# Cross-attention with a mixture-of-experts layer: three PSUM banks shared by row-maximum products and small operations

## The chip, the cores and the metric
One core of a Trainium2 chip runs the whole kernel. The metric is device microseconds of one execution; the time given is the median of several runs. Engines: PE (TensorE), DVE (VectorE), ACT (ScalarE), POOL (GpSimd), SP (SyncE, which issues transfers).

## What is computed
The reference, cut to what matters here:

```python
q = layernorm(x); k = v = ctx                        # x: 4 x 256 x 128, ctx: 4 x 512 x 128, 16 heads of 8
energy = einsum('nqhd,nkhd->nhqk', q, k)
energy = where(mask == 0, -1e20, energy)
attn = softmax(energy / sqrt(8), axis=3)
x = x + einsum('nhqk,nkhd->nqhd', attn, v).reshape(...) @ W_out.T + b_out
xt = layernorm(x)                                    # then a shared MLP and 8 experts, top 2 by softmax of xt @ gate.T
x = x + sum_e mlp_e(xt) * combine[:, e] + mlp_shared(xt)
```

## The kernel before
The attention runs as 16 steps n (four batches b of four head groups g, four heads each). A step has four positions u = 0 to 3. In each position PE computes the scores of 128 keys for the step's four heads and 256 queries into two of PSUM's banks 0 to 3 (`scores`, L1153), adds the mask by an identity matmul (`masked`, L1167), and ACT takes the exponential of both banks in one instruction (L488). The scores contract over 51 rows, so two row halves of the array work side by side: heads of group half c=0 on the first 64 rows, c=1 on the rest.

The exponential needs the row maximum beforehand. A second product of the same queries and keys, turned the other way (`max_scores`, L1116, 512 columns, one bank each), is reduced by DVE (`row_max`, L819). Each position does the two products (c=0 and c=1) of the tile that lies seven positions ahead (`LOOK`). From tile 7 on they alternate between banks 4 and 5 (`MAXB`, `MAXB + 1`), and each waits at L1113 until DVE has reduced the one two places before. Below, the products made by a step are called m0 to m7, two per position. When all maxima of the next step are there (m1), POOL splits them into three bf16 parts (`shift_parts`, L655 to L661), PE turns them (`shift`, L1069) and ACT copies them into the stacked queries (L425).

The values products of step n-1 (`values`, L1182, 16 matmuls at a time over all 128 rows) stand in u=0 and u=1; `transpose_out` (L1191) comes ahead of u=3, and DVE normalises (`normalize`, L828 and L832) behind the reductions of u=3.

Small operations share bank 7 (`MISC`), one after the other: `turn` (L1061, read by ACT at L418) turns half a batch of queries, `shift`, `oT` (L1073), `wout` (L1079, read by DVE in `residual`), `xT` (L1083, read at L451), `gate` (L1089, read by DVE at L843) and `cwT`. `misc_ops` says at which position each is done, "a" before and "b" behind the values. Each waits (`misc_free`) until the one before has been read. All engines run their instructions in the order written out here; a wait holds all that stands behind it on its engine. Behind the steps comes the expert stage, three matmuls per product (L1197).

Of the kernel before, what the change touches and what calls it, by code (L numbers as in the profile page):

```python
# [21 lines left out]
BF16 = mybir.dt.bfloat16  # L22
# [7 lines left out]
P = 128  # L30
B, SQ, D, SK = 4, 256, 128, 512
HEADS, DH = 16, 8
GH = 4
# [77 lines left out]
def build(nc, x, ctxT, ctx, mask, maskT, wo, bo, gateT, gbias, ffn, cst, idb, outT, comb):  # L111
    with ExitStack() as st:
# [32 lines left out]
        junk = sb("junk", [P, QT, SK], BF16)  # L145
# [6 lines left out]
        oT = sb("oT", [P, SQ])  # L152
# [4 lines left out]
        xhat = [sb(f"xhat{i}", [P, QT, D]) for i in range(2)]  # L157
        mhalf = sb("mhalf", [P, QT])
# [38 lines left out]

        def max_bank(n, w, c):

            tile = KT * n + w  # L200
            return (2 if tile < LOOK and tile % 2 else MAXB) + c
# [58 lines left out]
        def misc_ops(n, u, place):  # L260
            b, g = divmod(n, GROUPS)
            at = (g, u, place)
            ops = []
            if (u, place) == (1 if n else 2, "b") and n + 1 < STEPS:
                ops.append(("shift", n + 1))
            if b + 1 < B:
                ops += {(1, 3, "b"): [("turn", 2 * b + 2)], (3, 3, "a"): [("turn", 2 * b + 3)]}.get(at, [])
            if b:
                ops += {(1, 0, "a"): [("oT", b - 1)], (1, 1, "a"): [("wout", b - 1)], (2, 0, "b"): [("xT", b - 1)],
                        (2, 3, "a"): [("gate", b - 1)]}.get(at, [])  # L270
            if (n, u, place) == CWT0:
                ops.append(("cwT", 0))
            return ops
# [15 lines left out]
        misc_at = {op: i for i, op in enumerate(misc_all)}  # L289

# [103 lines left out]
        def _(act):  # L394
# [19 lines left out]
            def q_copy(i, pairs=PAIRS // 2):  # L414
                act.wait_ge(misc_written, misc_at["turn", i] + 1)
                b, half = divmod(i, 2)
                first = PAIRS // 2 * half
                nc.scalar.copy(q_st[b][:, first:first + pairs, :].rearrange("p r q -> p (r q)"),  # L418
                               ps[:, MISC, 0:P * pairs].bitcast(BF16)).then_inc(q_ok, 1)

            def shift_rows(n):

                b, g = divmod(n, GROUPS)
                act.wait_ge(misc_written, misc_at["shift", n] + 1)
                nc.scalar.copy(q_st[b][:, 2 * g:2 * g + 2, :].rearrange("p r q -> p (r q)"),  # L425
                               ps[:, MISC, 0:SQ].bitcast(BF16)).then_inc(shift_ok, 1)
# [7 lines left out]
            def oT_copy(b):  # L434
                act.wait_ge(misc_written, misc_at["oT", b] + 1)
                nc.scalar.copy(oT[:], ps[:, MISC, 0:SQ]).then_inc(oT_ok, 1)

            def cwT_copy(h):
                act.wait_ge(misc_written, misc_at["cwT", h] + 1)
                if h:  # L440
                    act.wait_ge(comb_out, 16 * h)
                nc.scalar.copy(cwT[:], ps[0:E * HT, MISC, 0:P]).then_inc(cwT_ok, 1)
# [5 lines left out]
            def x_copy(b):  # L448
                act.wait_ge(misc_written, misc_at["xT", b] + 1)
                c = slice(SQ * b, SQ * (b + 1))  # L450
                nc.scalar.copy(xn2[:, c], ps[:, MISC, 0:SQ]).then_inc(xn2_ok, 1)  # L451
                if b == B - 1:
                    nc.scalar.copy(xn2_p[0][:, c], ps[:, MISC, 0:SQ]).then_inc(xh_ok, 1)
# [309 lines left out]
        def _(dve):  # L763
# [40 lines left out]
            def row_max(n, w, groups=range(CG)):  # L804
# [9 lines left out]
                for c in groups:  # L814
# [4 lines left out]
                    V.tensor_tensor_reduce(out=junk[:, c, :], in0=ps[:, max_bank(n, w, c), :], in1=mask_b[:, QT * b + t, :],  # L819
# [15 lines left out]
            def residual(b):  # L835
                dve.wait_ge(misc_written, misc_at["wout", b] + 1)
                dve.wait_ge(xb_ok, b + 1)
                V.tensor_tensor(x1[:, QT * b:QT * (b + 1), :], ps[:, MISC, 0:SQ].rearrange("p (t d) -> p t d", t=QT),
                                xs[:, QT * b:QT * (b + 1), :], ALU.add).then_inc(x1_ok, 1)

            def gate_copy(b):
                dve.wait_ge(misc_written, misc_at["gate", b] + 1)
                V.tensor_copy(lg[:, QT * b:QT * (b + 1), :],  # L843
                              ps[:, MISC, 0:QT * E].rearrange("p (t e) -> p t e", e=E)).then_inc(lg_ok, 1)
# [189 lines left out]
        def _(pe):  # L1034
# [4 lines left out]
            def misc_free(k):  # L1039

                if k:
                    what, i = misc_all[k - 1]
                    pe.wait_ge(READ[what], i + 1)
                    if (what, i) == ("xT", B - 1):
                        pe.wait_ge(xl_ok, B)

            def misc_op(what, i):
                misc_free(misc_at[what, i])
                out = ps[:, MISC, :]
                if what == "turn":  # L1050
# [7 lines left out]
                    for k in range(PAIRS):  # L1058
                        r, t = divmod(k, QT)
                        bank = PVB if i == 0 and r >= 2 else MISC  # L1060
# [35 lines left out]
            def max_scores(n, w, groups=range(CG)):  # L1096
# [12 lines left out]
                for c in groups:  # L1109
                    r = CG * tile + c  # L1110
                    ring = CG * (2 if tile < LOOK else 1)
                    if r >= ring:
                        pe.wait_ge(max_taken, r - ring + 1)  # L1113
# [5 lines left out]
                    ins.then_inc(max_scored, 1)  # L1119

# [128 lines left out]
            for n in range(STEPS):  # L1249
                for u in range(KT):  # L1250
                    if (n, u) == (STEPS - 1, 0):
                        pe.wait_ge(max_taken, QT * GH * STEPS)
# [8 lines left out]
                    if n == 0 and u < TURN_AT:  # L1261
                        fill(3)
                    for c in range(CG):
                        if KT * n + u + LOOK < TILES:
                            max_scores(*divmod(KT * n + u + LOOK, KT), [c])
# [6 lines left out]
                    for op in misc_ops(n, u, "a"):  # L1272
                        misc_op(*op)
                    if u in VALUES_AT and n:
# [21 lines left out]
            def down(v):  # L1296
# [3 lines left out]
                if v == half_units(1)[0]:  # L1300
                    misc_free(len(misc_all))
# [78 lines left out]
```

## Time and profile before
| | us |
|---|---|
| median of 3 runs | 217.41 (217.29 to 217.44) |
| the profiled execution | 217.2 |
| its span | 215.4 |
| PE busy | 200.5 (93%) |
| DVE busy | 164.0 (76%) |
| ACT busy | 144.9 (67%) |
| POOL busy | 131.6 (61%) |
| TensorE clock granted, mean | 0.997 |

The span is what lies between the first and the last instruction; 1.8 us lie around it. PE is at the full clock all along, so its rows can be compared across stages. A row's duration on PE includes the way through the array: the distance of two starts tells what an operation costs those behind it.

### The profile page before, as it was taken

How to read it: one execution, taken by the hardware profiler on the slowest of the kernel's cores; microseconds unless marked ns; L12 is line 12 of the kernel's file. 1: busy time of each engine (PE TensorE's matmuls, PEld its weight loads, DVE VectorE, ACT ScalarE, POOL GpSimd, SP SyncE). 2: the span in 40 equal slices, each digit the busy share in tenths (PEclk: the TensorE clock that was granted, in tenths of full speed). 3: DMA queues.
4: the chain of work that ended last, by engine and by line, in shares of the span. 5: the costliest groups of instructions: out<-in, count | busy, mean ns of one | idle time of the engine just before them, and what ended most of it. 6: DMA issues, size and time to landing. Idle time of an engine off the chain costs nothing.

```text
span 215.4 us, 5606 instructions
## 1 busy us (share of the span) xinstructions
PE 200.5 (93%) x2166; PEld 126.2 (59%) x2166; DVE 164.0 (76%) x420; ACT 144.9 (67%) x181; POOL 131.6 (61%) x219
## 2 busy tenths in 40 slices
PE   1899999999999999999999999999989999999993
PEld 1564445454555544554544455788868888888871
DVE  4999988988798888987889901578986648667673
ACT  4672679888788787878877868468545455656541
POOL 6067997789797967936415800587804756567740
PEclk9999999999999999999999999999999999999998
DMA  5744995634017320040000003311005421422003
GB/s 168 252 99 102 279 319 166 174 78 166 3 36 235 100 76 3 0 125 6 3 0 3 0 6 108 113 52 49 2 6 148 166 53 34 142 76 68 0 0 97
DMA packets 14858, 18.91 MB, mean 88 GB/s; under 512 B 1456, under 2 KB 9456, under 8 KB 14832
## 3 DMA queue, kind: packets, MB, share of 16 engines
q1 hardware_dynamic: 14224, 18.17, 28.2%
q10 hardware_dynamic: 608, 0.39, 0.7%
q8 instruction: 17, 0.28, 0.6%
q14 instruction: 9, 0.07, 0.1%
HBM read 14.59 MB, written 0.56 MB: 70 GB/s over the span
## 4 chain that ended last, share of the span: by engine, by line
PE 68%; DVE 21%; issue 4%; ACT 3%; DMA 2%; POOL 0%; DVEq 0%; ACTq 0%
PE ps L1197 28%; PE ps L1182 15%; DVE junk L819 13%; PE ps L1116 8%; PE ps L1167 4%; PE ps L1153 4%; PE ps L1069 2%; DMA vN<-in_ctx 2%; PE ps L1061 2%; DVE g_p L983 1%; PE ps L1079 1%; DVE prob L978 1%; DVE k_st L983 1%; PE ps L1089 1%; PE ps L1073 1%
## 5 line engine op out<-in xcount | busy, mean ns | idle before, releaser
L819 DVE CUSTOM_DVE_ANT_0 junk<-ps,mask_b 128x512 bf16<-128x512 f32 x128 | 82.5, 687 | 11.9 <-PE ps L1116 11.5
L488 ACT ACTIVATE prob<-ps 128x1024 f32<-128x1024 f32 x64 | 65.5, 1026 | 21.5 <-PE ps L1167 21.4
L751 POOL TENSOR_TENSOR prob<-prob 128x512 f32<-128x512 f32 x32 | 44.5, 1412 | 38.2 <-ACT prob L506 28.5
L1116 PE MATMUL ps<-k_st,q_st 51*64 51x512 bf16 x256 | 43.0, 392 | 5.0 <-ACT q_st L418 0.8
L1197 PE MATMUL ps<-xn_p,w_p 128*128 128x512 f32 x168 | 42.8, 398 | 0.0
L1153 PE MATMUL ps<-q_st,k_st 51*64 51x256 bf16 x512 | 42.0, 278 | 0.0
L1197 PEld LDWEIGHTS ps<-xn_p,w_p 128*128 128x128 f32 x168 | 30.8, 188 | 6.9 <-issue 0.4
L1182 PE MATMUL ps<-prob,v_st 128*32 128x256 f32 x512 | 34.1, 385 | 0.2 <-ACT prob L488 0.2
L1116 PEld LDWEIGHTS ps<-k_st,q_st 51*64 51x64 bf16 x256 | 13.8, 104 | 25.1 <-issue 11.5
L506 ACT ACTIVATE prob<-ps 128x1024 f32<-128x1024 f32 x17 | 17.5, 1028 | 16.2 <-PE ps L1197 14.3
L1167 PE MATMUL ps<-mask_t,identb 64*64 64x512 bf16 x128 | 24.7, 377 | 0.0
L1167 PE MATMUL ps<-mask_s,identb 64*64 64x512 bf16 x128 | 24.7, 378 | 0.0
L1182 PEld LDWEIGHTS ps<-prob,v_st 128*32 128x32 f32 x512 | 13.4, 109 | 14.6 <-ACT prob L488 6.2
L655 POOL CAST q_wide<-rmax 128x8 bf16<-128x8 f32 x16 | 5.6, 352 | 19.9 <-DVE rmax L819 19.9
L1153 PEld LDWEIGHTS ps<-q_st,k_st 51*64 51x64 bf16 x512 | 16.3, 105 | 1.7 <-issue 1.3
L978 DVE TENSOR_TENSOR ps<-prob,ps 128x1024 f32<-128x1024 f32 x11 | 13.5, 1227 | 3.1 <-POOL prob L751 2.7
L1222 PE MATMUL ps<-identb 128*128 128x256 bf16 x48 | 8.8, 323 | 4.6 <-DMA identb<-in_idb 4.6
L1167 PEld LDWEIGHTS ps<-mask_s,identb 64*64 64x64 bf16 x128 | 12.6, 106 | 0.0
L1167 PEld LDWEIGHTS ps<-mask_t,identb 64*64 64x64 bf16 x128 | 12.4, 106 | 0.0
L1197 PE MATMUL ps<-xn_p,k_st 128*128 128x512 f32 x48 | 12.1, 395 | 0.0
L1197 PE MATMUL ps<-k_st,w_p 128*128 128x512 f32 x42 | 11.1, 400 | 0.8 <-DVE k_st L983 0.8
L983 DVE TENSOR_TENSOR k_st<-ps,k_st 128x1024 fp32r<-128x1024 f32 x5 | 6.1, 1224 | 6.9 <-ACT k_st L513 6.9
(139 smaller groups left out, 334.9 us busy)
## 6 DMA issues: line engine op xcount, KB each, us to landing
prob<-comb_dram SPq DMA_DIRECT2D x16, 256.0 KB, 3.3
w_raw<-in_ffn SPq DMA_DIRECT2D x9, 384.0 KB, 4.1
k_st<-k_part SPq DMA_DIRECT2D x36, 64.0 KB
mask_i<-in_mask SPq DMA_DIRECT2D x4, 512.0 KB, 4.7
mask_ti<-in_maskT SPq DMA_DIRECT2D x4, 512.0 KB, 6.1
mask_s<-mask_t SPq DMA_DIRECT2D x8, 128.0 KB, 2.8
vN<-in_ctx SPq DMA_DIRECT2D x1, 768.0 KB, 8.1
kT<-in_ctxT SPq DMA_DIRECT2D x1, 512.0 KB, 8.9
```

The costliest lines, as they stand in the source:

```text
L488: nc.scalar.activation(prob[n % 2][:, u].rearrange("p j q -> p (j q)"), ps[:, bank:bank + 2, :].rearrange("p a q -> p (a q)"), ACT.Exp, sc ...
L506: nc.scalar.activation(sil[v % 2], ps[:, H1(v):H1(v) + MT, :].rearrange("p m t -> p (m t)"), ACT.Silu).then_inc(sil_ok, 1)
L751: G.tensor_tensor(own, own, cb[k % 3], ALU.mult).then_inc(scaled_ok, 1)
L819: V.tensor_tensor_reduce(out=junk[:, c, :], in0=ps[:, max_bank(n, w, c), :], in1=mask_b[:, QT * b + t, :], scale=1.0, scalar=LOWEST, op0=A ...
L978: V.tensor_tensor(product(v), sil[v % 2], ps[:, bank:bank + MT, :].rearrange("p m t -> p (m t)"), ALU.mult).then_inc(gat_ok, 1)
L983: V.tensor_tensor(g_p[v % 2][1].rearrange("p m t -> p (m t)"), product(v), g_p[v % 2][0].bitcast(F32).rearrange("p m t -> p (m t)"), ALU.s ...
L1116: ins = T.matmul(ps[half:half + RG, max_bank(n, w, c), :], rows(q_st, b, c)[:, 2 * g + i, P * t + half:P * t + half + RG], rows(k_st, b, c ...
L1153: T.matmul(ps[half:half + RG, 2 * (u % 2) + c, SQ * i:SQ * (i + 1)], rows(k_st, b, c)[:, 2 * g + i, P * u + half:P * u + half + RG], rows( ...
L1167: ins = T.matmul(ps[half:half + RG, 2 * (u % 2) + c, :].rearrange("p (i q) -> p i q", i=2), identb[RG * c:RG * (c + 1), 0, RG * c:RG * (c ...
L1182: ins = T.matmul(ps[32 * j:32 * j + 32, PVB, 0:SQ], v_st[:, n % GROUPS, u, j, :], prob[n % 2][:, u, j, :], start=(u == 0), stop=(u == KT - 1),
L1197: ins = T.matmul(ps[:, bank, :], lhs[a], rhs[b], start=start and k == 0, stop=stop and k == 2, skip_group_check=True)
L1222: T.matmul(ps[:, PVB, 0:2 * P], identb[:, 0, :], identb[:].rearrange("p a b -> p (a b)"), start=True, stop=True)
```

## The change
Banks 7, 4 and 5 become one ring (`RING`). All products from tile 7 on and all small operations take its banks in turn, in the order in which PE does them; `home` holds the bank of each, `earlier` the operation whose reader it has to wait for, three places before. In the last step all small operations use bank 7 again.

`units` divides a position's products: those done beside the scores (`own`) and those done behind the small operations "a" and in front of the values (`ahead`). In u=1 of every step one product, the first of the next position, is done ahead, in odd steps one in u=0 too. By these functions an even step makes m0, m1 in u=0, m2, m3 and then m4 in u=1, m5 in u=2, m6, m7 in u=3; an odd one m0, m1 and then m2 in u=0, m3 and then m4 in u=1, m5 in u=2, m6, m7 in u=3. DVE's own order stays as it was, but `junk` has three parts.

The second `turn` of a batch moves from (3, 3, "a") to (3, 2, "b"), and `gate` from (2, 3, "a") to (2, 2, "b"), both now right ahead of the output transposes. `oT` has no tile of its own any more: it lies in `xhat[1]`. The readers L418, L425, L436, L442, L451, L453, L838 and L843 read bank `home[...]` in place of bank 7 (left out below where only that changes).

```diff
@@ -142,19 +142,19 @@
         q_st = [sb(f"q_st{b}", [P, PAIRS, SQ], BF16) for b in range(B)]
         v_st = sb("v_st", [P, GROUPS, KT, GH, 32])
-        junk = sb("junk", [P, QT, SK], BF16)
+        junk = sb("junk", [P, 3, SK], BF16)
         rmax = sb("rmax", [P, 2, QT * GH])
         s_rest = sb("s_rest", [P, QT * GH])
...
         rsum = sb("rsum", [P, QT, GH])
         o_nat = sb("o_nat", [P, QT, HEADS, DH])
-        oT = sb("oT", [P, SQ])
         stat = [sb(f"stat{i}", [P, QT, 6]) for i in range(2)]
         mv = [sb(f"mv{i}", [P, QT, 2]) for i in range(2)]
...
         rstd = [sb(f"rstd{i}", [P, QT]) for i in range(2)]
         xhat = [sb(f"xhat{i}", [P, QT, D]) for i in range(2)]
+        oT = xhat[1][:].rearrange("p t d -> p (t d)")
         mhalf = sb("mhalf", [P, QT])
         x1 = xs
@@ -195,10 +195,24 @@
         H3 = [2, 4]
+        RING = [MISC, MAXB, MAXB + 1]
+        def sooner(n, u):
+            return u == 1 or (u == 0 and n % 2 == 1)
+        def units(n, u):
+            first = CG * (KT * n + u + LOOK)
+            mine = range(first + sooner(n, u - 1), first + CG + sooner(n, u))
+            return [[r for r in mine if r < CG * TILES and (r < first + CG) == now] for now in (True, False)]
         def max_bank(n, w, c):
             tile = KT * n + w
-            return (2 if tile < LOOK and tile % 2 else MAXB) + c
+            if tile < LOOK:
+                return (2 if tile % 2 else MAXB) + c
+            return home["max", CG * tile + c]
         def rows(st, b, c):
@@ -264,10 +278,10 @@
                 ops.append(("shift", n + 1))
             if b + 1 < B:
-                ops += {(1, 3, "b"): [("turn", 2 * b + 2)], (3, 3, "a"): [("turn", 2 * b + 3)]}.get(at, [])
+                ops += {(1, 3, "b"): [("turn", 2 * b + 2)], (3, 2, "b"): [("turn", 2 * b + 3)]}.get(at, [])
             if b:
                 ops += {(1, 0, "a"): [("oT", b - 1)], (1, 1, "a"): [("wout", b - 1)], (2, 0, "b"): [("xT", b - 1)],
-                        (2, 3, "a"): [("gate", b - 1)]}.get(at, [])
+                        (2, 2, "b"): [("gate", b - 1)]}.get(at, [])
             if (n, u, place) == CWT0:
                 ops.append(("cwT", 0))
@@ -287,6 +301,27 @@
         misc_all += [(w, B - 1) for w in ("oT", "wout", "xT", "gate")] + [("cwT", 1)]
         misc_at = {op: i for i, op in enumerate(misc_all)}
+        home, earlier = {}, {}
+        holder = {MISC: None, MAXB: ("max", CG * (LOOK - 1)), MAXB + 1: ("max", CG * LOOK - 1)}
+        def settle(op, bank):
+            home[op], earlier[op], holder[bank] = bank, holder[bank], op
+        for op in misc_all[:3]:
+            settle(op, MISC)
+        places = 0
+        for n in range(STEPS):
+            for u in range(KT):
+                own, ahead = units(n, u)
+                ahead = [("max", r) for r in ahead]
+                for op in [("max", r) for r in own] + misc_ops(n, u, "a") + ahead + misc_ops(n, u, "b"):
+                    settle(op, RING[places % len(RING)] if n < STEPS - 1 else MISC)
+                    places += 1
+        for op in misc_all[-5:]:
+            settle(op, MISC)
         block = st.enter_context(nc.Block())
@@ -416,14 +451,14 @@
                 first = PAIRS // 2 * half
                 nc.scalar.copy(q_st[b][:, first:first + pairs, :].rearrange("p r q -> p (r q)"),
-                               ps[:, MISC, 0:P * pairs].bitcast(BF16)).then_inc(q_ok, 1)
+                               ps[:, home["turn", i], 0:P * pairs].bitcast(BF16)).then_inc(q_ok, 1)
             def shift_rows(n):
...
                 act.wait_ge(misc_written, misc_at["shift", n] + 1)
                 nc.scalar.copy(q_st[b][:, 2 * g:2 * g + 2, :].rearrange("p r q -> p (r q)"),
-                               ps[:, MISC, 0:SQ].bitcast(BF16)).then_inc(shift_ok, 1)
+                               ps[:, home["shift", n], 0:SQ].bitcast(BF16)).then_inc(shift_ok, 1)
             def pv_copy(n):
...
@@ -816,7 +851,7 @@
                         dve.wait_ge(max_taken, CG * (GH * n + w - 1) + c + 1)
                     col = GH * t + CG * i + c
-                    V.tensor_tensor_reduce(out=junk[:, c, :], in0=ps[:, max_bank(n, w, c), :], in1=mask_b[:, QT * b + t, :],
+                    V.tensor_tensor_reduce(out=junk[:, (CG * tile + c) % 3, :], in0=ps[:, max_bank(n, w, c), :], in1=mask_b[:, QT * b + t, :],
                                            scale=1.0, scalar=LOWEST, op0=ALU.add, op1=ALU.max,
                                            accum_out=rmax[:, n % 2, col:col + 1]).then_inc(max_taken, 1)
...
@@ -1036,17 +1071,19 @@
             READ = {"turn": q_ok, "shift": shift_ok, "oT": oT_ok, "wout": x1_ok, "xT": xn2_ok, "gate": lg_ok, "cwT": cwT_ok}
-            def misc_free(k):
-
-                if k:
-                    what, i = misc_all[k - 1]
+            READ["max"] = max_taken
+            def taken(op):
+                if op:
+                    what, i = op
                     pe.wait_ge(READ[what], i + 1)
-                    if (what, i) == ("xT", B - 1):
+                    if op == ("xT", B - 1):
                         pe.wait_ge(xl_ok, B)
             def misc_op(what, i):
-                misc_free(misc_at[what, i])
-                out = ps[:, MISC, :]
+                taken(earlier[what, i])
+                out = ps[:, home[what, i], :]
                 if what == "turn":
                     b, half = divmod(i, 2)
@@ -1057,7 +1094,7 @@
                     for k in range(PAIRS):
                         r, t = divmod(k, QT)
-                        bank = PVB if i == 0 and r >= 2 else MISC
+                        bank = PVB if i == 0 and r >= 2 else home[what, i]
                         ins = T.transpose(ps[:, bank, RG * k:RG * (k + 1)].bitcast(BF16), wide[:, t, PAIRS // 2 * half + r],
                                           identb[:, 0, :])
@@ -1108,15 +1145,20 @@
                 for c in groups:
                     r = CG * tile + c
-                    ring = CG * (2 if tile < LOOK else 1)
-                    if r >= ring:
-                        pe.wait_ge(max_taken, r - ring + 1)
+                    if tile >= LOOK:
+                        taken(earlier["max", r])
+                    elif r >= 2 * CG:
+                        pe.wait_ge(max_taken, r - 2 * CG + 1)
                     for part in range(CG):
                         half = RG * part
...
                                        rows(k_st, b, c)[:, 2 * g + i, :], start=True, stop=True, skip_group_check=True)
                     ins.then_inc(max_scored, 1)
+            def max_unit(r):
+                tile, c = divmod(r, CG)
+                max_scores(*divmod(tile, KT), [c])
             def turn_k0(i):
@@ -1249,7 +1291,8 @@
                 for u in range(KT):
                     if (n, u) == (STEPS - 1, 0):
-                        pe.wait_ge(max_taken, QT * GH * STEPS)
+                        taken(holder[MAXB])
+                        taken(holder[MAXB + 1])
                         h1(0)
                     if u == TURN_AT and n:
@@ -1260,9 +1303,10 @@
                     if n == 0 and u < TURN_AT:
                         fill(3)
+                    own, ahead = units(n, u)
                     for c in range(CG):
-                        if KT * n + u + LOOK < TILES:
-                            max_scores(*divmod(KT * n + u + LOOK, KT), [c])
+                        if c < len(own):
+                            max_unit(own[c])
                         if (n, u) != (0, 0):
                             scores(n, u, 1 - c)
@@ -1271,6 +1315,8 @@
                     for op in misc_ops(n, u, "a"):
                         misc_op(*op)
+                    for r in ahead:
+                        max_unit(r)
                     if u in VALUES_AT and n:
                         values(n - 1, VALUES_AT[u])
@@ -1298,7 +1344,7 @@
                     pe.wait_ge(on_ok, STEPS)
                 if v == half_units(1)[0]:
-                    misc_free(len(misc_all))
+                    taken(holder[MISC])
                 for m in range(MT):
                     pe.wait_ge(*low_ready(v, m))
```

## Rows read from the trace of the kernel before
**Rows 1.** The page, part 1: busy time, share of the span, instructions, by engine.
```profile
PE 200.5 (93%) x2166; PEld 126.2 (59%) x2166; DVE 164.0 (76%) x420; ACT 144.9 (67%) x181; POOL 131.6 (61%) x219
```
**Rows 2.** Waits, 27 to 118 us: who waited for whom, us in total, times, longest.
```profile
DVE junk L819 <- PE ps L1116: 11.4, 20, 0.9
...
PEld ps L1116 <- DVE rmax L819: 6.4, 17, 0.4
```
**Rows 3.** Timeline, PE, step 8, u=2: start us, us, line, shapes, count.
```profile
78.69 0.40 PE L1116 MATMUL ps<-k_st,q_st 51*64 51x512 bf16 x2
78.70 0.51 PE L1153 MATMUL ps<-q_st,k_st 51*64 51x256 bf16 x6
78.94 0.38 PE L1116 MATMUL ps<-k_st,q_st 51*64 51x512 bf16 x2
...
79.15 0.38 PE L1167 MATMUL ps<-mask_t,identb 64*64 64x512 bf16 x1
...
79.47 0.44 PE L1191 MATMUL ps<-cs,pv_sb 128*128 128x128 f32 x2
```
**Rows 4.** Timeline, PE, step 8, u=3 and step 9, u=0.
```profile
79.99 0.40 PE L1116 MATMUL ps<-k_st,q_st 51*64 51x512 bf16 x2
...
80.51 0.40 PE L1116 MATMUL ps<-k_st,q_st 51*64 51x512 bf16 x2
...
80.75 0.38 PE L1167 MATMUL ps<-mask_s,identb 64*64 64x512 bf16 x1
...
81.28 0.40 PE L1116 MATMUL ps<-k_st,q_st 51*64 51x512 bf16 x2
...
81.80 0.40 PE L1116 MATMUL ps<-k_st,q_st 51*64 51x512 bf16 x2
```
**Rows 5.** The chain that ended last, merged: start us, us, what (turning; oT's transposes).
```profile
74.33 0.55 PE ps L1061 x8
...
82.43 0.37 PE ps L1073 x2
```
**Rows 6.** Timeline, DVE, steps 8 and 9: reductions, then the normalisation, the next reduction.
```profile
79.14 0.69 DVE L819 CUSTOM_DVE_ANT_0 junk<-ps,mask_b 128x512 bf16<-128x512 f32 x1 [0.69 <-PE ps L1116]
...
79.76 0.69 DVE L819 CUSTOM_DVE_ANT_0 junk<-ps,mask_b 128x512 bf16<-128x512 f32 x1
...
81.66 0.20 DVE L828 RECIPROCAL rsum<-ps 128x8 f32<-128x8 f32 x1
81.89 0.22 DVE L832 TENSOR_TENSOR o_nat<-ps,rsum 128x64 f32<-128x64 f32 x1
82.03 0.68 DVE L819 CUSTOM_DVE_ANT_0 junk<-ps,mask_b 128x512 bf16<-128x512 f32 x1
```
**Rows 7.** Timeline, PE, step 14, u=1, a position without products.
```profile
120.06 0.42 PE L1153 MATMUL ps<-q_st,k_st 51*64 51x256 bf16 x8
120.30 0.38 PE L1167 MATMUL ps<-mask_s,identb 64*64 64x512 bf16 x1
```
**Rows 8.** Timeline, PE, step 0: a lone product, then a full-array matmul.
```profile
20.12 0.40 PE L1116 MATMUL ps<-k_st,q_st 51*64 51x512 bf16 x2
20.46 0.39 PE L1222 MATMUL ps<-identb 128*128 128x256 bf16 x2
```
**Rows 9.** Timeline, ACT: exponential and turning's copy (step 7); exponential of step 8, u=3.
```profile
74.39 1.02 ACT L488 ACTIVATE prob<-ps 128x1024 f32<-128x1024 f32 x1 [0.58 <-PE ps L1167]
75.31 1.01 ACT L418 COPY q_st<-ps 128x1024 bf16<-128x1024 bf16 x1
...
81.20 1.02 ACT L488 ACTIVATE prob<-ps 128x1024 f32<-128x1024 f32 x1 [0.58 <-PE ps L1167]
```
**Rows 10.** Timeline, POOL, step 7: first and last of the shift's four operations.
```profile
69.88 0.62 POOL L655 CAST q_wide<-rmax 128x8 bf16<-128x8 f32 x1 [0.83 <-DVE rmax L819]
...
71.15 0.23 POOL L661 TENSOR_TENSOR q_wide<-s_rest,q_wide 128x8 bf16<-128x8 f32 x1
```
**Rows 11.** Timeline, PE, step 7: the shift's transposes.
```profile
71.56 0.40 PE L1069 MATMUL ps<-identb,q_wide 128*128 128x128 bf16 x4
```

More of the change, by code:

```diff
@@ L435, in oT_copy @@
                 act.wait_ge(misc_written, misc_at["oT", b] + 1)
-                nc.scalar.copy(oT[:], ps[:, MISC, 0:SQ]).then_inc(oT_ok, 1)
+                nc.scalar.copy(oT, ps[:, home["oT", b], 0:SQ]).then_inc(oT_ok, 1)
             def cwT_copy(h):
@@ L441, in cwT_copy @@
                     act.wait_ge(comb_out, 16 * h)
-                nc.scalar.copy(cwT[:], ps[0:E * HT, MISC, 0:P]).then_inc(cwT_ok, 1)
+                nc.scalar.copy(cwT[:], ps[0:E * HT, home["cwT", h], 0:P]).then_inc(cwT_ok, 1)
             def route_exp(h):
@@ L450, in x_copy @@
                 c = slice(SQ * b, SQ * (b + 1))
-                nc.scalar.copy(xn2[:, c], ps[:, MISC, 0:SQ]).then_inc(xn2_ok, 1)
+                nc.scalar.copy(xn2[:, c], ps[:, home["xT", b], 0:SQ]).then_inc(xn2_ok, 1)
                 if b == B - 1:
-                    nc.scalar.copy(xn2_p[0][:, c], ps[:, MISC, 0:SQ]).then_inc(xh_ok, 1)
+                    nc.scalar.copy(xn2_p[0][:, c], ps[:, home["xT", b], 0:SQ]).then_inc(xh_ok, 1)
             def w_high(e):
@@ L837, in residual @@
                 dve.wait_ge(xb_ok, b + 1)
-                V.tensor_tensor(x1[:, QT * b:QT * (b + 1), :], ps[:, MISC, 0:SQ].rearrange("p (t d) -> p t d", t=QT),
+                V.tensor_tensor(x1[:, QT * b:QT * (b + 1), :], ps[:, home["wout", b], 0:SQ].rearrange("p (t d) -> p t d", t=QT),
                                 xs[:, QT * b:QT * (b + 1), :], ALU.add).then_inc(x1_ok, 1)
@@ L843, in gate_copy @@
                 V.tensor_copy(lg[:, QT * b:QT * (b + 1), :],
-                              ps[:, MISC, 0:QT * E].rearrange("p (t e) -> p t e", e=E)).then_inc(lg_ok, 1)
+                              ps[:, home["gate", b], 0:QT * E].rearrange("p (t e) -> p t e", e=E)).then_inc(lg_ok, 1)
             def misc_use(what, i):
```

## The prediction
> **What bounds the kernel now.** I read the page's busy times first: PE is busy for 93% of the span, DVE for 76% [rows 1]. So the change can give back only what PE loses, and cost only what it adds to PE's order or makes PE wait for. Next the waits between 27 and 118 us, where the steps with both products run [rows 2]: DVE's row maxima (L819) sit idle 11.4 us for want of a product, and PE's product (L1116) is held 6.4 us in 17 places for want of a free bank. Both at once mean that DVE starves in one part of a step and PE in another. The timeline shows where. A position u is one exponential's worth of work; m0 to m7 are the eight products of a step, two per position.
>
> In an unhindered position (here u=2 of step 8), the two products start 0.25 us apart, the masks at 0.46, and what follows at 0.78 [rows 3]. At u=3 and the next step's u=0 it is otherwise [rows 4]: from the output transposes (79.47) to the first product 0.52 us, where such a pair of fp32 transposes takes 0.37 [rows 5]: 0.15 lost. The second product comes 0.52 after the first, not 0.25: 0.27 lost. From the masks to the next product 0.53 (80.75 to 81.28), where a slot is 0.21: 0.32 lost. Then 0.27 again. On DVE these same microseconds are full (a reduction each 0.62 us), while it had been idle 0.69 before 79.14 [rows 6].
>
> **What the third bank takes away.** With three banks, m6 and m7 of u=3 find banks that were read long ago. The 0.15 + 0.27 = 0.42 us of u=3 goes in steps 1 to 13: 13 x 0.42 = 5.5 us. At u=0, old waits of 0.32 + 0.27 = 0.59 stand only where no turning or gate lay between; five such boundaries (2 to 3, 4 to 5, 8 to 9, 12 to 13, 13 to 14): 2.9 us. Steps 0 and 1 are left out: DVE is nearly full there. I take no change, bounded by -0.5 (PE's leads grow) and +0.5 (two positions of that wait at 0.25).
>
> **What the move of second turning and gate brings.** Masks are followed by a full-array operation after 0.32 us (79.15 to 79.47, rows 3), by another 64-row slot after 0.21. Beside the transposes, each moved operation saves one such passage: 3 turnings and 3 gates, 6 x 0.11 = 0.7 us. The gate's reader on DVE (L843) follows the reductions of u=2 and finds DVE idle; no queue of SP or POOL is passed. The new home of oT in xhat costs nothing: between its last reader (the xT transposes) and the next oT lie three steps.
>
> **What products in front of the values cost.** Today a product runs beside scores of the other half of the rows: a position without products takes 0.56 us (0.24 to the masks [rows 7], and 0.32 as in rows 3) against 0.78, so two products side by side cost 0.22. Alone, a product takes a whole slot: 0.21 after masks, and 0.34 between two full-array operations (20.12 to 20.46) [rows 8]. By code: step n even puts m4 after the masks of u=1, with m2 and m3 in the position: 0.21 each in steps 2, 4 to 12: 1.3 us. Steps 3, 7, 11 put m2 behind u=0 (0.21 each, 0.6); their m4 comes with only m3 before it, the halves carry three slots each, and it is free. Steps 5, 9, 13 put m2 behind oT and m4 behind wout, alone between full-array work: 2 x 0.33 x 3 = 2.0 us. Sum 3.9. A position that holds only its second product stays at 0.78: the second half still has product, scores and mask. Bounds: 0 for the free ones, 0.21 each (1 us in all) if they don't overlap.
>
> **What the ring makes PE wait for.** The ring gives each operation the bank of the one three places before; a shift, turning, oT, wout, xT or gate takes a place as well. Let u=3 start at 0; DVE starts m6 at 0.45 (78.69 to 79.14, rows 3 and 6) and m7 at 1.06; a bank is written again 0.75 after its reduction began (79.76 to 80.51) or, for the first product of a position, 0.85 (79.14 to 79.99); I take 0.75 for m1 and 0.80 for m0 and m2.
> - m1 of the next step gets m6's bank: 0.45 + 0.75 = 1.20, PE is there at 0.67 + 0.24 = 0.91. Wait 0.29 in steps 3, 5, 7, 9, 11, 13, 14: 2.0 us. Behind a first turning it gets m7's bank: 1.82 against 1.56, 0.26 in steps 2, 6, 10: 0.8 us.
> - m2 behind u=0 in steps 3, 7, 11 gets m7's bank: 1.86 against 1.64: 0.7 us.
> - m0 of steps 4, 8, 12 gets the second turning's bank. ACT does its copy (L418) after the exponential of u=2, which begins 0.45 after the masks (80.75 to 81.20, rows 4 and 9); the copy begins 0.92 later and takes 1.01 [rows 9]; with 0.1 for the signal it is free 2.48 after the masks. PE is back after 0.32 (passage), 0.55 (turning) [rows 5], 0.37 (transposes) and 0.67 (u=3), 1.91. Wait 0.57 x 3 = 1.7 us. Behind PE nothing else can go; the exponentials queue after that copy, but are wanted later.
> - Steps 5, 9, 13: oT needs the last group normalised. DVE ends m7 at 1.67, and normalisation ends about 0.52 later (81.66 to 82.11 and the signal, rows 6): 2.19. PE is there at 1.75 (m1 at 1.20, masks 0.23 on, passage 0.32): 0.44. This path from u=3 to oT is the old one; so the old 0.59 becomes 0.29 + 0.44. Then m2 needs m0's bank, and DVE starts m0 only at 2.04 (81.66 to 82.03): free at 2.84, PE there at 2.56: 0.28. Together 0.72 x 3 = 2.2 us. Queued behind m2 are the values, so all of it counts.
> Sum of new waits 7.4 us.
>
> **Sum:** -5.5 - 2.9 - 0.7 + 3.9 + 7.4 = +2.2, rounded down to +2.1 for the copies of the start. The profiled execution took 217.2 us (span 215.4), 0.2 below the median 217.41. What PE loses by step 14 reaches the end, since the expert stage is one chain of PE work. So the median goes to 219.5.
>
> **A rule of the skill against the trace.** In the unhindered position six score matmuls start ahead of the second product, of which two stand behind it in the program (78.70 x6 before 78.94), so a blocked instruction of one row half is passed by the other half's [rows 3]. That is why I take positions with one product at 0.78. The Trainium skill, TensorE: Matmul & The Clock Gate, section The mechanism, says that matmuls start and end strictly in program order and only weight loads are pulled ahead; by that the sum would be that of the rival below. The trace speaks against it here by those two matmuls.
>
> **Rivals.**
> A, faster: the waits for banks do not come about. Price: without those of m1 and m2 (2.0 + 0.8 + 0.7) the time is 216.0; without any of the 7.4, 212.1. It decides from 5.3 us of waits downwards. For it: DVE had 11.4 us of idle time to draw on [rows 2]. Against it: m6 can't be read sooner than PE makes it, and from there on m1, oT and m0 go by DVE's 0.62 per reduction.
> B, strict order: in 13 positions with only m5 and 3 with only m3 the first half's scores begin at 0.35, so masks 0.10 late; in steps 3, 7, 11 also m4 adds 0.31: 1.6 + 0.9 = +2.5, giving 222.0.
> C, the shift comes late: in step 7 POOL's four operations behind the maxima end at 71.38 and PE's shift begins at 71.56 [rows 10, 11], 0.18 us of slack. In the new order m1's reduction ends at 3.27 after u=3 (m0 at 2.04, two of 0.62), POOL begins 0.07 later and takes 1.50 as it does here (69.88 to 71.38), 4.84, against a shift at 4.96 in steps 3 and 7. If every shift were 0.3 late, 13 x 0.3 = +3.9: 223.4.
> D, no change: new waits of 5.3 us just pay for the old ones: 217.4.
>
> **How the numbers follow.** Forecast (218.3 to 220.7) 0.50; A 0.25; D 0.10; B 0.08; C 0.07. A comparison of this kernel can tell about 0.2% (0.4 us) from no change. Faster is A, 0.25; within is D, 0.10; slower is the rest, 0.65. The range starts at A's mild form, 216.0, which leaves out about 0.12 of A, and ends at B's 222.2, which leaves out C.
>
> **What the profile after would show.** Right: u=3 with products 0.25 apart straight after the transposes; at u=0 the second product some 0.5 after the first; PE idle before the first product of steps 4, 8, 12 until ACT's L418; oT waiting for L832; lone products with 0.21 to 0.34 each; a batch (four steps) about 1 us longer than today. Wrong: u=0 with products 0.25 apart (A), masks 0.56 into a position with one product (B), or the shift transposes waiting on POOL (C). If DVE reads a bank's product sooner than 0.45 after PE starts it, or frees it sooner than 0.75, the sum falls by each such wait.

## The result and the profile after

| kernel | median us | ratio to before, 95% interval |
|---|---|---|
| before | 217.43 (217.29 to 217.61) | |
| changed | 220.20 (220.07 to 221.22) | 1.0133 [1.0111, 1.0155] |

The change costs 2.8 us; 2.1 were forecast. The profiled execution of the changed kernel took 221.22 us, 1.0 more than its median, and its span is 4.0 us longer than before. Not all of that is the change. These are the same stretch of the start in both kernels (us, busy time by engine, granted clock, DMA), the changed one first:

```profile
10.90:16.40 5.50, 5.50 (x54) 3.32 (x54) 4.51 (x15) 3.04 (x3) 3.53 (x4) 0.69 0.40 97
```
```profile
10.90:16.40 5.50, 5.50 (x68) 3.41 (x64) 5.46 (x18) 3.95 (x4) 3.62 (x5) 1.00 0.41 100
```

In this execution PE had 0.69 of its clock there, averaged over the stretch, and got 54 matmuls done in place of 68. The output transposes of step 1 start 1.14 us late (31.67 against 30.53), before a step's pattern has begun. From there to those of step 15 the changed kernel takes 2.71 us more, and behind them the two spans differ by 0.15 us. It is these 2.71 us that the change makes, and that the median shows. The page of the changed kernel, busy times by engine (rows 1 has its counterpart):

```profile
PE 202.8 (92%) x2166; PEld 129.2 (59%) x2166; DVE 164.9 (75%) x420; ACT 145.6 (66%) x181; POOL 130.8 (60%) x219
```

As many matmuls as before, 2.3 us more of PE busy. The waits from 27 to 118 us, as in rows 2:

```profile
DVE junk L854 <- PE ps L1154: 12.1, 29, 0.8
...
PEld ps L1154 <- DVE rmax L854: 4.3, 14, 0.4
...
PE ps L1154 <- ACT q_st L453: 1.7, 3, 0.6
PE ps L1110 <- DVE o_nat L867: 1.4, 3, 0.5
```

The product's wait for a bank has shrunk from 6.4 to 4.3 us, but DVE is no better fed (12.1 us idle for want of a product against 11.4), and two waits of PE are new: three for the turning's copy (L453), three of oT's transposes for the normalisation (L867). PE's timeline, u=3 of step 8 and u=0 of step 9, to be held against rows 4:

```profile
81.87 0.44 PE L1233 MATMUL ps<-cs,pv_sb 128*128 128x128 f32 x2
82.24 0.40 PE L1154 MATMUL ps<-k_st,q_st 51*64 51x512 bf16 x2
...
82.48 0.38 PE L1154 MATMUL ps<-k_st,q_st 51*64 51x512 bf16 x2
...
82.69 0.38 PE L1209 MATMUL ps<-mask_t,identb 64*64 64x512 bf16 x1
...
83.10 0.40 PE L1154 MATMUL ps<-k_st,q_st 51*64 51x512 bf16 x2
...
83.44 0.40 PE L1154 MATMUL ps<-k_st,q_st 51*64 51x512 bf16 x2
...
83.68 0.38 PE L1209 MATMUL ps<-mask_s,identb 64*64 64x512 bf16 x1
...
84.52 0.41 PE L1110 MATMUL ps<-cs,o_nat 128*128 128x128 f32 x2 [0.45 <-DVE o_nat L867]
85.03 0.40 PE L1154 MATMUL ps<-k_st,q_st 51*64 51x512 bf16 x2
85.37 1.07 PE L1224 MATMUL ps<-prob,v_st 128*32 128x256 f32 x16
```

DVE in the same stretch (reductions of m6 and m7 of u=3, end of the normalisation; rows 6 before), then ACT's exponentials of u=2 and u=3, then the oT transposes of the kernel before, which follow rows 4:

```profile
82.68 0.69 DVE L854 CUSTOM_DVE_ANT_0 junk<-ps,mask_b 128x512 bf16<-128x512 f32 x1 [0.44 <-PE ps L1154]
...
83.30 0.69 DVE L854 CUSTOM_DVE_ANT_0 junk<-ps,mask_b 128x512 bf16<-128x512 f32 x1
...
84.15 0.23 DVE L867 TENSOR_TENSOR o_nat<-ps,rsum 128x64 f32<-128x64 f32 x1
```
```profile
81.98 2.18 ACT L523 ACTIVATE prob<-ps 128x1024 f32<-128x1024 f32 x2 [0.19 <-PE ps L1209]
```
```profile
82.36 0.44 PE L1073 MATMUL ps<-cs,o_nat 128*128 128x128 f32 x2
```

The third bank does what it should: u=3 starts straight behind the transposes and its products stand 0.24 apart. At u=0 0.20 is lost before the first product (0.41 where a slot is 0.21) and 0.10 before the second. The second waits for m6's bank: m6's reduction starts at 82.68, the product at 83.44. The first does not wait for a bank, as m5's, which it takes, is read from 81.54 on. By the code (`scores_free`) its position waits for the exponential of u=2, which starts at 81.98, takes 1.02 and so ends at 83.00; the product starts at 83.10. The prediction did not have this wait, and no run isolates it. Then oT waits: it starts 2.28 us behind u=3, where before it was 2.37 (rows 4, from 79.99 to 82.36). From the output transposes to oT it is 2.65 us (81.87 to 84.52) against 2.89 (79.47 to 82.36): of the 1.01 us that PE lost there before (0.42 and 0.59), 0.24 are gained, and the rest has gone into the waits, of which the one for DVE's chain m6, m7, normalisation ends last. With the product in front of the values it is another 0.85 us from oT to the values (84.52 to 85.37), where oT alone takes 0.37: 0.48 more.

### The profile page after: what moved, and what is told of

It reads as the page before. It is cut to its first block, busy times and chain, and to the rows that moved or that the text cites. A ratio compares the mean times of both kernels' runs of the same rounds, so it can differ in the third digit from the quotient of the medians.

```text
span 219.4 us, 5608 instructions
## 1 busy us (share of the span) xinstructions
PE 202.8 (92%) x2166; PEld 129.2 (59%) x2166; DVE 164.9 (75%) x420; ACT 145.6 (66%) x181; POOL 130.8 (60%) x219
## 4 chain that ended last, share of the span: by engine, by line
PE 71%; DVE 12%; ACT 6%; POOL 4%; issue 3%; DMA 2%; POOLq 0%; DVEq 0%; ACTq 0%
PE ps L1239 28%; PE ps L1224 14%; PE ps L1154 9%; PE ps L1209 5%; DVE junk L854 5%; PE ps L1195 4%; PE ps L1106 2%; ACT prob L523 2%; DMA vN<-in_ctx 2%; PE ps L1233 2%; ACT q_st L453 2%; PE ps L1264 1%; DVE g_p L1018 1%; PE ps L1116 1%; DVE prob L1013 1%
## 5 line engine op out<-in xcount | busy, mean ns | idle before, releaser
L786 POOL TENSOR_TENSOR prob<-prob 128x512 f32<-128x512 f32 x32 | 43.5, 1380 | 39.3 <-ACT prob L541 29.8
L1154 PE MATMUL ps<-k_st,q_st 51*64 51x512 bf16 x256 | 44.0, 399 | 4.0 <-ACT q_st L453 2.4
L1195 PE MATMUL ps<-q_st,k_st 51*64 51x256 bf16 x512 | 39.3, 277 | 0.0
L1209 PE MATMUL ps<-mask_t,identb 64*64 64x512 bf16 x128 | 28.8, 378 | 0.0
L1209 PE MATMUL ps<-mask_s,identb 64*64 64x512 bf16 x128 | 28.5, 377 | 0.0
L1154 PEld LDWEIGHTS ps<-k_st,q_st 51*64 51x64 bf16 x256 | 13.3, 105 | 23.5 <-issue 13.9
L1224 PEld LDWEIGHTS ps<-prob,v_st 128*32 128x32 f32 x512 | 14.0, 109 | 16.1 <-issue 6.9
L1195 PEld LDWEIGHTS ps<-q_st,k_st 51*64 51x64 bf16 x512 | 15.7, 105 | 1.9 <-issue 1.5
L1239 PE MATMUL ps<-xn_p,k_st 128*128 128x512 f32 x48 | 12.1, 395 | 0.0
```

Source lines behind the costliest of these rows:

```text
L786: G.tensor_tensor(own, own, cb[k % 3], ALU.mult).then_inc(scaled_ok, 1)
L1154: ins = T.matmul(ps[half:half + RG, max_bank(n, w, c), :], rows(q_st, b, c)[:, 2 * g + i, P * t + half:P * t + half + RG], rows(k_st, b, c ...
L1195: T.matmul(ps[half:half + RG, 2 * (u % 2) + c, SQ * i:SQ * (i + 1)], rows(k_st, b, c)[:, 2 * g + i, P * u + half:P * u + half + RG], rows( ...
L1209: ins = T.matmul(ps[half:half + RG, 2 * (u % 2) + c, :].rearrange("p (i q) -> p i q", i=2), identb[RG * c:RG * (c + 1), 0, RG * c:RG * (c ...
L1224: ins = T.matmul(ps[32 * j:32 * j + 32, PVB, 0:SQ], v_st[:, n % GROUPS, u, j, :], prob[n % 2][:, u, j, :], start=(u == 0), stop=(u == KT - 1),
L1239: ins = T.matmul(ps[:, bank, :], lhs[a], rhs[b], start=start and k == 0, stop=stop and k == 2, skip_group_check=True)
```

## The experiments

Each change is given against the changed kernel unless it says otherwise. Gains and losses by step below are differences of the starts of the output transposes of successive steps. The ratios are to the kernel before as it was measured again beside each group of runs: 217.43 us beside e1 to e4, 217.34 beside e5 to e8, 217.51 beside e9 and e10.

### 1 to 4: the parts alone

`e1_ring_alone`:
```diff
-            return u == 1 or (u == 0 and n % 2 == 1)
+            return False
...
-                ops += {(1, 3, "b"): [("turn", 2 * b + 2)], (3, 2, "b"): [("turn", 2 * b + 3)]}.get(at, [])
+                ops += {(1, 3, "b"): [("turn", 2 * b + 2)], (3, 3, "a"): [("turn", 2 * b + 3)]}.get(at, [])
...
-                        (2, 2, "b"): [("gate", b - 1)]}.get(at, [])
+                        (2, 3, "a"): [("gate", b - 1)]}.get(at, [])
```


> The ring of three banks alone: every product beside its scores again (sooner returns False), second turning and gate back at u=3. Theory (lone products and the waits that the new order brings cost more than the third bank gives): the waits of u=3 and u=0 go (8.4 us), the second product of u=0 waits 0.26 to 0.29 us (3.5 us in all), oT waits 0.44 us three times for the normalisation (1.3 us); 213.8 us, and no wait above 0.1 us at u=3. Rival (the products in front of the values are what keeps VectorE fed; without them a third bank only moves the wait): within 1 us of before, 216.5 to 218.5, with VectorE idle before the reductions of u=2 as before.

`e2_ring_moves`: only the first of these edits (no product ahead of the values), with turning and gate where the changed kernel has them.

> The ring and both moves, but no product in front of the values. Theory: as the ring alone, with six passages of 0.11 us saved (0.7 us) and the first product of steps 4, 8 and 12 held 0.57 us by the turning's copy in place of 0.26 us; 214.1 us, 6 us less than the changed kernel. Rival (the lone products cost little, the waits of the ring are what counts): 218 to 220 us.

`e3_ring_ahead`: only the other two, turning and gate back at u=3, with the products ahead.

> The changed kernel with second turning and gate back at u=3, so only the moves are undone. Theory: the wait of 0.57 us for the turning's copy in steps 4, 8, 12 goes and a wait of 0.26 us for the second product comes, the wait of m2 in steps 3, 7, 11 shrinks, six passages of 0.11 us come back: 0.5 to 1.2 us less than the changed kernel, 219.0 to 219.7. Rival (the moves are the good part of the change): 0.7 us more, 220.9.

`e4_moves_alone`, against the kernel before:
```diff
-                ops += {(1, 3, "b"): [("turn", 2 * b + 2)], (3, 3, "a"): [("turn", 2 * b + 3)]}.get(at, [])
+                ops += {(1, 3, "b"): [("turn", 2 * b + 2)], (3, 2, "b"): [("turn", 2 * b + 3)]}.get(at, [])
...
-                        (2, 3, "a"): [("gate", b - 1)]}.get(at, [])
+                        (2, 2, "b"): [("gate", b - 1)]}.get(at, [])
```


> The kernel before with second turning and gate moved next to the output transposes, nothing else. Theory: the passages saved (0.7 us) and the waits of u=3 that they now cover (2.1 us) are paid for by the waits of 0.59 us at the five u=0 that they no longer cover (2.9 us): 217.5, no change. Rival (the passages are all that counts): 216.7 us.

| | ring | moves | ahead | median us | ratio, 95% interval |
|---|---|---|---|---|---|
| before | | | | 217.43 | |
| e1 | x | | | 216.17 | 0.9943 [0.9930, 0.9956] |
| e2 | x | x | | 217.05 | 0.9988 [0.9973, 1.0003] |
| e3 | x | | x | 219.52 | 1.0096 [1.0083, 1.0110] |
| e4 | | x | | 218.75 | 1.0061 [1.0049, 1.0073] |
| changed | x | x | x | 220.20 | 1.0133 [1.0111, 1.0155] |

The ring alone makes the kernel faster by 1.3 us. The products in front of the values cost 3.35 us without the moves (e3 less e1) and 3.15 with them (changed less e2). The moves cost 0.9 us on the ring (e2 less e1), 0.7 with everything (changed less e3), and 1.3 us on the old kernel. Only e3 came out in the range of its theory. e1 is 2.4 us above its theory (213.8) and 0.3 below the range of its rival, that a third bank only moves the wait; and DVE is idle for want of a product for 11.0 us from 27 to 118 us, nearly the 11.4 of before, as that rival had it. e2 is 3.0 us above its theory (214.1) and 1.0 below its rival; by its interval it cannot be told from the kernel before. The moves are no gain anywhere, and e4 fell outside both expectations. By step the ring alone gains 0.10 to 0.19 us in each of steps 1 to 13 and loses 0.44 in step 14.

Why the moves cost: two boundaries of the kernel before, from u=3's first product to the next step's values, first one with a turning between them, then one without:

```profile
31.04 0.40 PE L1116 MATMUL ps<-k_st,q_st 51*64 51x512 bf16 x2
...
33.45 0.42 PE L1182 MATMUL ps<-prob,v_st 128*32 128x256 f32 x4
...
37.85 0.40 PE L1116 MATMUL ps<-k_st,q_st 51*64 51x512 bf16 x2
...
40.22 0.42 PE L1182 MATMUL ps<-prob,v_st 128*32 128x256 f32 x4
```

2.41 us with the turning, 2.37 without: behind u=3 a turning of 0.55 us costs 0.04, as it stands where PE would wait for DVE. The kernel with the moves alone, step 3, where the turning is ahead of the transposes:

```profile
44.45 0.62 PE L1061 MATMUL ps<-identb,q_wide 128*128 128x128 bf16 x8
44.91 0.39 PE L1191 MATMUL ps<-cs,pv_sb 128*128 128x128 f32 x2
45.23 0.40 PE L1116 MATMUL ps<-k_st,q_st 51*64 51x512 bf16 x2
...
46.52 0.40 PE L1116 MATMUL ps<-k_st,q_st 51*64 51x512 bf16 x2 [0.40 <-DVE rmax L819]
...
47.60 0.64 PE L1182 MATMUL ps<-prob,v_st 128*32 128x256 f32 x8
```

Still 2.37 us from 45.23 to 47.60, with PE idle within, and the turning's 0.46 us now stand outside. Part comes back since u=3 no longer waits; what stays is 0.22 us for the turning of step 3 (0.46 in its step, less 0.24 in the next), 0.50 for each later batch's gate and turning together, and 0.18 for the last gate: 0.22 + 2 x 0.50 + 0.18 = 1.4 us from step 1 to step 15. This profile has another 0.35 from before step 1, so 1.75 in all; the median has 1.3.

### 5 to 7: what the values wait for

The ring alone, step 2 to 3: masks of u=0 and the values on PE, then the end of the normalisation on DVE.

```profile
39.60 0.38 PE L1209 MATMUL ps<-mask_s,identb 64*64 64x512 bf16 x1
...
40.45 0.85 PE L1224 MATMUL ps<-prob,v_st 128*32 128x256 f32 x12 [0.45 <-DVE o_nat L867]
```
```profile
40.07 0.23 DVE L867 TENSOR_TENSOR o_nat<-ps,rsum 128x64 f32<-128x64 f32 x1
```

The values write the bank whose other half the normalisation reads (L1179 of the kernel before waits for `on_ok`). They could start 0.32 behind the masks and start 0.85 behind, 0.15 after DVE's end. The prediction had this wait for oT alone. To test it, the normalisation is put between DVE's two reductions of u=3, `e5_norm_between`, against `e1_ring_alone`:

```diff
+                    early = u == TURN_AT and n in (2, 4, 8, 12, 13)
                     if KT * n + u + LOOK < TILES:
-                        row_max(*divmod(KT * n + u + LOOK, KT))
+                        row_max(*divmod(KT * n + u + LOOK, KT), [0] if early else range(CG))
                     if u == TURN_AT and n:
                         normalize(n - 1)
+                    if early:
+                        row_max(*divmod(KT * n + u + LOOK, KT), [1])
```


> The ring of three banks alone, and in steps 2, 4, 8, 12 and 13 (no turning or gate behind u=3) VectorE normalises between its two reductions of u=3, not behind them. Theory (with a third bank the values of u=0, or oT, wait for the normalisation, which ends 2.2 to 2.3 us after u=3 begins): at these five boundaries the values or oT begin about 0.5 us sooner, 2.5 us less than the ring alone, 213.7 us. Rival (they wait for the second product's bank, the normalisation only happens to end then): the second product gets its bank as before and nothing changes, 216.2 us.

`e6_norm_between_last_gate`, against e5:

```diff
-                        (2, 3, "a"): [("gate", b - 1)]}.get(at, [])
+                        (2, 2, "b") if b == B - 1 else (2, 3, "a"): [("gate", b - 1)]}.get(at, [])
```

> The same with the last gate alone moved next to the output transposes. Theory: the first expert product waits 0.45 us for the last gate's reader, since the gate has a bank of the ring, and step 13's boundary has no other cover: 0.3 to 0.5 us less than without this move, 213.3 us. Rival (a move of the gate always costs its 0.54 us): 214.2 us.

`e7_before_norm_between`: the edit of e5 in the kernel before.

> The kernel before with the same place of the normalisation in steps 2, 4, 8, 12, 13. Theory: with two banks the second product of u=0 waits for the second reduction of u=3, which now comes 0.4 us later: 0.4 us more at each of five boundaries, 219.3 us. Rival (the normalisation binds there too): 1 to 2 us less, 215.5 to 216.5 us.

| | median us | ratio, 95% interval |
|---|---|---|
| e5 | 215.77 | 0.9919 [0.9894, 0.9945] |
| e6 | 215.19 | 0.9891 [0.9865, 0.9916] |
| e7 | 219.45 | 1.0092 [1.0059, 1.0124] |

e5, the same place as above, PE:

```profile
39.25 0.38 PE L1212 MATMUL ps<-mask_s,identb 64*64 64x512 bf16 x1
...
39.57 0.64 PE L1227 MATMUL ps<-prob,v_st 128*32 128x256 f32 x8
```

The values follow the masks at 0.32. This boundary is 1.84 us from u=3's first product at 37.73, against 2.36 in e1: that the values waited for the normalisation is shown. But the whole gained 0.4 us, not 2.5, and is nearer to the rival's 216.2 than to the theory's 213.7. At the boundaries with oT, PE and DVE of e5 show why:

```profile
81.40 0.44 PE L1113 MATMUL ps<-cs,o_nat 128*128 128x128 f32 x2 [0.35 <-DVE rmax L854]
```
```profile
80.65 0.68 DVE L854 CUSTOM_DVE_ANT_0 junk<-ps,mask_b 128x512 bf16<-128x512 f32 x1
```

oT has m7's bank. The reduction of m7 starts at 80.65, and 0.75 later oT starts: the bank has taken the place of the normalisation as last wait. By step, e5 gains over e1 0.36 us behind step 13 and 0.07 behind each of steps 4, 8 and 12, and loses 0.10 and 0.05 from step 5 to 6 and from 9 to 10; behind step 2 the values come 0.52 sooner, but the shift that follows waits for POOL, and the step is no shorter. That shift in e5, and the second product of u=0 in e7:

```profile
42.89 0.38 PE L1109 MATMUL ps<-identb,q_wide 128*128 128x128 bf16 x4 [0.47 <-POOL q_wide L696]
```
```profile
40.55 0.40 PE L1119 MATMUL ps<-k_st,q_st 51*64 51x512 bf16 x2 [0.48 <-DVE rmax L819]
```

With two banks (e7) the same edit costs 0.37 us at each of the five boundaries, since the second product of u=0 waits for m7's bank: the theory's 219.3 came out as 219.45. What is worth doing behind the third bank is a loss without it. Moving the last gate as well (e6) takes off another 0.6 us by the medians, 0.4 by the steps, where 0.3 to 0.5 were expected: from step 13 to 14 it takes 0.47 us more than e5, from 14 to 15 0.84 less.

### 8 to 10: products ahead, the changed kernel, and the last gate

`e8_ahead_u1`, against `e3_ring_ahead`:
```diff
-            return u == 1 or (u == 0 and n % 2 == 1)
+            return u == 1
```


> The ring, turning and gate at u=3, products in front of the values in u=1 alone (the one in u=0 of odd steps is back beside its scores). Theory (a lone product costs its slot wherever it stands): three products between oT and the values go, 0.33 us and some 0.3 us of waiting for a bank each, and little in steps 3, 7 and 11, where the values wait for the normalisation anyway: 1.5 to 2 us less than with both, 217.5 to 218.0; and 1.3 to 1.8 us more than the ring alone. Rival (only waits for banks count, the slots run beside other work): the same as the ring alone, 216.2 us.

218.20 us, 1.0037 [1.0018, 1.0055]: 1.3 us less than e3 and 2.0 more than e1. The theory had 217.5 to 218.0 and missed by 0.2; the rival (216.2) is refuted. Its two halves show in the steps: against e1, each step from 1 to 12 is 0.13 us longer, a step with wout 0.24; against e3, the three oT steps are 0.5 us shorter each, the one behind step 2 is 0.19 longer, and the others are alike within 0.04. A lone product costs 0.22 us of PE where it stands (0.33 between full-array operations), but DVE gets on with it, and u=3 then comes to a DVE that is idle: 0.09 us come back.

`e9_after_norm_between`: the edit of e5 in the changed kernel, in steps 3, 7, 11 and 13.

> The changed kernel, with the normalisation between the two reductions of u=3 in steps 3, 7, 11 and 13 (there neither a product in front of the values nor oT follows in the next u=0). Theory (the values of u=0 wait for the normalisation): 0.5 us less behind step 13, where only the bank of the first reduction is waited for besides, and 0.1 us less behind steps 3, 7, 11, where the turning's copy holds the first product until 1.4 us after u=3: 0.8 us less than the changed kernel, 219.4 us. Rival (they wait for a bank): no change, 220.2 us.

219.69 us, 1.0094 [1.0075, 1.0112], 0.5 less than the changed kernel; by step 0.43 behind step 13 and 0.10 each in steps 3, 7 and 11, 0.73 in all, of which step 14 gives back 0.08. The theory had 0.8. So in the changed kernel, too, the values wait for the normalisation. Its own rows behind step 13, masks and values:

```profile
121.69 0.38 PE L1209 MATMUL ps<-mask_s,identb 64*64 64x512 bf16 x1
...
122.53 0.84 PE L1224 MATMUL ps<-prob,v_st 128*32 128x256 f32 x10 [0.45 <-DVE o_nat L867]
```

`e10_last_in_one_bank`, against e5:
```diff
-                    settle(op, RING[places % len(RING)] if n < STEPS - 1 else MISC)
+                    settle(op, RING[places % len(RING)] if op[0] == "max" or 4 * n + u < 57 else MISC)
```


> The ring alone with the normalisation between, and from step 14, u=1 on all small operations in bank 7 alone, as before the change (gate at u=3). Theory: the first expert product no longer waits 0.45 us for the last gate's reader, and that boundary keeps its gain of 0.5 us: 215.3 us, 0.45 us less than without this. Rival (the expert product waits there for something else): 215.8 us.

215.24 us, 0.9898 [0.9879, 0.9917]. The gate and the first expert product in e5, then in e10:

```profile
121.49 0.61 PE L1129 MATMUL ps<-gate_sb,xn 128*128 128x8 f32 x4
122.42 0.93 PE L1242 MATMUL ps<-xn_p,w_p 128*128 128x512 f32 x3 [0.32 <-issue]
```
```profile
121.38 0.61 PE L1129 MATMUL ps<-gate_sb,xn 128*128 128x8 f32 x4
121.84 1.41 PE L1242 MATMUL ps<-xn_p,w_p 128*128 128x512 f32 x5
```

0.93 us become 0.46: the expert product waits for the readers of banks 4 and 5, and the gate lay in one of them. The theory's 215.3 came out. This is also the 0.44 us that e1 lost in step 14. e10 and e6 are alike within their spread, at 215.2 us: the ring of three banks, with the normalisation between the reductions in five steps, without products ahead and without the moves of the three turnings and the first gates, beats both kernels, by 1.0% and 2.3%.

## Why the prediction came out as it did

**Direction and size.** Slower by 2.8 us against 2.1, within the forecast's own 218.3 to 220.7. It was the balance of 9.1 us of gains and 11.3 us of costs, and several terms were off. The ring alone gained 2.4 us less than its terms say (e1), and the products in front of the values cost 2.0 to 2.3 less than theirs: the two errors cancel, and that the sum came within 0.7 us of the measured time is in part luck.

**The third bank takes 0.42 us from u=3:** right, in each of steps 1 to 13 (transposes to first product 0.31 to 0.37 in place of 0.52, and on to the second 0.25 in place of 0.52; 81.87, 82.24 and 82.48 above). What was wrong is that these microseconds would stay won behind u=3.

**The moves save 0.7 us:** this step was wrong, and in sign. The passages are saved, and turning to transposes takes 0.46 in place of 0.55 (45.04 and 45.50 in the changed kernel, shown below). But the sum credited them beside a window, from u=3 to the values, whose length DVE sets. Inside it a turning costs 0.04 us, outside its full time. The five boundaries of 0.59 us were counted as those without cover; that the moves uncover five more was seen only as waits for banks.

**Products in front of the values, 3.9 us:** the slots are as costed. wout, the lone product behind it and the values, then a position with one product, step 9 in the changed kernel:

```profile
87.14 0.71 PE L1116 MATMUL ps<-wo_sb,xhat 128*128 128x128 f32 x4
87.78 0.40 PE L1154 MATMUL ps<-k_st,q_st 51*64 51x512 bf16 x2
88.11 1.07 PE L1224 MATMUL ps<-prob,v_st 128*32 128x256 f32 x16
...
89.44 0.40 PE L1154 MATMUL ps<-k_st,q_st 51*64 51x512 bf16 x2
...
89.70 0.38 PE L1209 MATMUL ps<-mask_t,identb 64*64 64x512 bf16 x1
89.71 0.38 PE L1209 MATMUL ps<-mask_s,identb 64*64 64x512 bf16 x1
89.79 0.27 PE L1195 MATMUL ps<-q_st,k_st 51*64 51x256 bf16 x2
```

0.33 us for the lone product, and 0.77 for the position with one (89.44 to the transposes at 90.21). With the waits of m2 the forecast charged 5.4 us to these products (3.9 + 0.7 + 3 x 0.28); undoing them gave 3.2 to 3.4. In u=0 of step 3 the product m2 and its wait cost nothing: the values start 2.65 us behind the output transposes with it in the changed kernel and 2.65 without it in e8, as they wait for the normalisation anyway. And e8 shows a lone product giving back 0.09 us at the next u=3.

**Waits of the ring, 7.4 us.** First and second product of u=0 together lose 0.30 against 0.29, for m1 starts where its bank sets it; but 0.20 of these are the first product's wait for the exponential of u=2. The turning's copy: forecast free 2.48 behind the masks, and it is. PE, then ACT, steps 3 and 4:

```profile
44.73 0.38 PE L1209 MATMUL ps<-mask_s,identb 64*64 64x512 bf16 x1
...
45.04 0.62 PE L1098 MATMUL ps<-identb,q_wide 128*128 128x128 bf16 x8
45.50 0.39 PE L1233 MATMUL ps<-cs,pv_sb 128*128 128x128 f32 x2
...
46.28 0.38 PE L1209 MATMUL ps<-mask_t,identb 64*64 64x512 bf16 x1
...
47.22 0.40 PE L1154 MATMUL ps<-k_st,q_st 51*64 51x512 bf16 x2 [0.56 <-ACT q_st L453]
```
```profile
46.07 1.01 ACT L453 COPY q_st<-ps 128x1024 bf16<-128x1024 bf16 x1
```

44.73 to 47.22 is 2.49; PE was back sooner than forecast, so it lost 0.72 and not 0.57. oT's 0.44 was measured as 0.52 (84.52 less 83.68 less 0.32), m2 behind it 0.14 in place of 0.28.

**The step that was missing:** not only oT but the values too stand behind the normalisation, and where neither a turning nor a gate fills the boundary it is their last wait. Behind step 13 the forecast had them at the end of the masks; they came 0.52 us later (0.84 less 0.32), and in steps 4, 8 and 12 0.12. e5 and e9 show this wait; e7 shows that with two banks it is not the last one. It is also about half of why the ring alone gave 1.3 us and not 3.6: at the boundaries without a turning or gate DVE's chain of two reductions and a normalisation allows 2.36 us and no less, where there were 2.37 from the old, later start of u=3. Steps 2 to 3 and 13 to 14 gained 0.15 us each, where the terms give 0.42 + 0.59 - 0.29 = 0.72. Another 0.44 of the missing 2.4 us is the wait for the last gate's bank (e10), which the forecast for e1 did not have; the rest is 0.05 to 0.1 us in each of the other steps. Taking the wait for the normalisation away returns little by itself (0.4 us in e5), since m7's bank or POOL's parts of the shift come next.

**Rivals.** A: the waits did come about. B: refuted by the position above, which takes 0.77 and whose masks of one row half start at 0.26; its own sum gives 222.0, not the 222.2 named as the end of the range. The Trainium skill's rule (TensorE: Matmul & The Clock Gate, The mechanism), by which matmuls start in program order, does not hold in this trace: two mask matmuls start at 89.70 and 89.71, ahead of two scores at 89.79 that stand before them in the program. C: POOL is in no wait of PE in the table of waits above or in its longer form for the changed kernel; but in e5, with PE faster, it did hold the shift behind step 2, by 0.47 us. D fell with the result. Not settled: the start. The output transposes of step 1 start between 30.5 and 31.0 us in these kernels (the changed one's 31.67 apart), and 0.35 apart in before and e4, which have the same program up to there; no run isolated it.

## What to carry to other kernels

When a buffer is added, follow the consumer's chain from the last producer to everything that waits for its end, not only to the next write of a buffer; here it ran through two reductions and a normalisation to the values, and set the length of the stretch once the third bank was there. Work that stands inside such a stretch is nearly free (0.04 us for 0.55) and costs all of its time when it is moved out, however neatly it fits elsewhere. Work that runs beside other work on disjoint rows of the array (two products for 0.22 us) should be taken away from there only for something worth 0.2 to 0.3 us each.

## What the runs showed of the hardware

With 64-row halves in use, PE does not hold one half back for the other: two mask matmuls of one half started before two scores of the other that stand ahead of them in the program (89.70 and 89.71 against 89.79), as scores passed a product in rows 3. A reader's bank could be written again 0.75 us after a reduction of 0.69 us began: in the kernel before (79.76 to 80.51) and in e5 (80.65 to 81.40), and 0.76 in the changed one (82.68 to 83.44). In the changed kernel's profiled execution PE's granted clock was 0.69 on average from 10.9 to 16.4 us: 0.50 to 0.53, the lower of its two levels (1.2 GHz), in each microsecond from 11 to 14, and full (2.4 GHz) again from 15. PE had been busy for only 0.23 us of the microsecond before it, against 0.28 in the kernel before, where the clock stayed full; from 5.4 to 10.9 us both did the same 34 matmuls, in 3.92 and 4.56 us of busy time. That execution is 1.0 us above its median.
